# GpSimd's weight splits one operation a step, released beside VectorE's reads of PSUM

**Profile.** How to read it: one execution, slowest core, us unless ns; L and a number is a source line. 1 busy time by engine, 2 the same in 40 slices (tenths; PEclk the granted TensorE clock), 3 DMA queues, 4 the chain that set the end, 5 groups by cost and what they waited for, 6 DMA issues and landing times. The chain is left out here.

```text
span 1064.6 us, 13367 instructions
## 1 busy us (share of the span) xinstructions
PE 962.3 (90%) x3621; PEld 610.6 (57%) x3621; DVE 897.9 (84%) x2312; ACT 830.1 (78%) x1336; POOL 113.3 (11%) x111
## 2 busy tenths in 40 slices
PE   5799999999999999999999999998998469999993
PEld 3555555555555555555555555555555157787772
DVE  6769999999999999999999999999976457788864
ACT  4689999989999999999899998998888424544452
POOL 3200000000000000000000002003000012422333
PEclk9999999999999999999999999999999769999997
DMA  8000000000000000000020000000001000000000
GB/s 323 1 0 1 1 1 1 0 1 1 1 0 1 1 1 0 1 1 1 1 84 1 1 1 1 1 1 1 1 13 67 0 0 2 11 11 12 11 21 20
DMA packets 8185, 15.86 MB, mean 15 GB/s; under 512 B 945, under 2 KB 5425, under 8 KB 7985
## 3 DMA queue, kind: packets, MB, share of 16 engines
q1 hardware_dynamic: 7680, 14.82, 3.9%
q10 hardware_dynamic: 432, 0.20, 0.1%
HBM read 12.92 MB, written 2.10 MB: 14 GB/s over the span
## 5 line engine op out<-in xcount | busy, mean ns | idle before, releaser
L477 ACT ACTIVATE hid<-R,par 128x512 f32<-128x512 f32 x224 | 148.5, 698 | 15.5 <-PE R L677 13.6
L777 PE MATMUL Oa<-hid,wraw 128*128 128x512 f32 x256 | 133.5, 604 | 1.2
L777 PE MATMUL Ob<-hid,wraw 128*128 128x512 f32 x256 | 131.4, 596 | 0.0
L675 PE MATMUL R<-x_h,wf_h 128*128 128x512 f32 x224 | 105.7, 472 | 0.9 <-ACT hid L477 0.9
L675 PE MATMUL R<-xr_h,wqkv_h 128*128 128x512 f32 x160 | 87.6, 548 | 17.0 <-DVE cen L1506 10.3
L1121 DVE SCALAR_TENSOR_TENSOR y<-x,par,y 128x512 f32<-128x512 f32 x120 | 87.4, 747 | 11.4 <-ACT y L486 11.0
L458 ACT ACTIVATE rs<-SV,eps_ln 128x512 f32<-128x512 f32 x128 | 88.3, 690 | 10.1 <-PE SV L815 7.3
L1132 DVE TENSOR_TENSOR y_l<-y,y_h 128x512 fp32r<-128x512 f32 x128 | 94.5, 738 | 1.2
L677 PE MATMUL R<-x_h,wf_l 128*128 128x512 f32 x224 | 87.9, 393 | 0.0
L676 PE MATMUL R<-x_l,wf_h 128*128 128x512 f32 x224 | 87.9, 392 | 0.0
L463 ACT ACTIVATE rs<-rs 128x512 f32<-128x512 f32 x128 | 80.7, 630 | 1.2
(11 more groups left out here) (215 smaller groups left out, 2457.0 us busy)
## 6 DMA issues: line engine op xcount, KB each, us to landing
wraw<-w_dram SPq DMA_DIRECT2D x7, 768.0 KB, 11.7
x<-x_dram SPq DMA_DIRECT2D x8, 256.0 KB, 5.8
Q<-x_dram SPq DMA_DIRECT2D x1, 2048.0 KB, 7.6
out_dram<-reluq SPq DMA_DIRECT2D x8, 256.0 KB, 2.3
wraw<-w_dram SPq DMA_DIRECT2D x2, 512.0 KB, 4.0
wraw<-w_dram SPq DMA_DIRECT2D x1, 576.0 KB, 6.2
wraw<-row_dram SPq DMA_DIRECT2D x1, 512.0 KB, 5.3
wraw<-bias_dram SPq DMA_DIRECT2D x1, 512.0 KB, 6.2
```

The costliest lines, as they stand in the source:

```text
L477: nc.scalar.activation(hid[:, m * CH:(m + 1) * CH], HIDDEN[m][:, :], GELU, bias=param(u // 4, BF1 + m % FB)).then_inc(hid_done, 1)
L675: nc.tensor.matmul(bank, w_h, a_h, start=True, stop=False)
L777: mm = nc.tensor.matmul(O[h][:, :], raw(u // 4, WF2 + j * P, P), hid[:, m * CH:(m + 1) * CH], start=(j == 0), stop=(j == FB - 1))
```

**Timings so far.**

- median of 3 runs: 1067.29 us
- the profiled execution: 1066.67 us
- its span, from first to last instruction: 1064.6 us
- mean granted TensorE clock: 0.975 of full speed
- TensorE busy: 962.3 us (90%), 3621 matmuls
- VectorE busy: 897.9 us (84%)
- ScalarE busy: 830.1 us (78%)
- GpSimd busy: 113.3 us (11%), 111 instructions

**Reference program.**

```python
def _block(x, p):
    ...
    q = jnp.einsum('nld,da->nla', x, Wq) + bq
    ...
    Q = jax.nn.elu(q) + 1.0
    K = jax.nn.elu(k) + 1.0
    KV = jnp.einsum('nsh,nsh->nh', K, v)
    Ksum = jnp.sum(K, axis=1)
    Z = 1.0 / (Q * Ksum[:, None, :] + EPS_Z)
    V = Q * KV[:, None, :] * Z
    attn = jax.nn.gelu(jnp.einsum('nla,ad->nld', V, Wo) + bo)
    x = _layernorm(attn + residual, ln1_s, ln1_b)
    residual = x
    h = jax.nn.gelu(jnp.einsum('nld,df->nlf', x, Wf1) + bf1)
    ff = jax.nn.gelu(jnp.einsum('nlf,fd->nld', h, Wf2) + bf2)
    x = _layernorm(ff + residual, ln2_s, ln2_b)
```

**Patch.** GpSimd's program gets a `step` of its own in the attention loop. In step s it first waits for `xl_done[1]` of unit s - 3, second half (from s = 3 on), and then does one of the four operations of a split: layer l's four operations come in steps 4l - 4 to 4l - 1. From s = 21 on it waits a second time in each step, for `xh_done[0]` of unit s - 1, first half, and then does one part of the expert preparation; centring and scaling of w1 are cut into halves. The casts of the bias (`high_bias`, step 29) and one subtraction (`low_bias(1)`, step 30) stand behind the first wait, all other parts behind the second.

For that, five of the six expert loads are issued after layer 3 instead of layer 4, in another order, and the sixth, `on_g` and `on_b`, at the old place with a semaphore `on_loaded`; they lie 1024 columns lower in `wraw`. `prepare_mean` goes to the head of step 20. `add_on_b` loses a wait that is always fulfilled.

```diff
-        on_g = raw_part(7 * EW, P)
-        on_b = raw_part(7 * EW + P, P)
+        on_g = raw_part(6 * EW, P)
+        on_b = raw_part(6 * EW + P, P)
...
+        on_loaded = sem("on_loaded")
...
-            last = 5 * 4 - 1
-            sp.wait_ge(wqkv_set, 5)
-            sp.wait_ge(wf_set, 5)
-            sp.wait_ge(wo_mm, upto(last, 1))
-            sp.wait_ge(wf2_mm, upto(last, 1))
+            def wait_for_layer(l):
+
+                last = 4 * l + 3
+                sp.wait_ge(wqkv_set, l + 1)
+                sp.wait_ge(wf_set, l + 1)
+                sp.wait_ge(wo_mm, upto(last, 1))
+                sp.wait_ge(wf2_mm, upto(last, 1))
+
+
+            wait_for_layer(3)
             sp.dma_start(w1, w1_in).then_inc(moe_loaded, 16)
+            sp.dma_start(g_all, row_in[0:1, 0:EW].to_broadcast([P, EW])).then_inc(moe_loaded, 16)
+            sp.dma_start(moe_small[:, :], moe_in).then_inc(moe_loaded, 16)
+            sp.dma_start(b_raw, bias_in).then_inc(moe_loaded, 16)
             sp.dma_start(w2, w2_in).then_inc(moe_loaded, 16)
-            sp.dma_start(g_all, row_in[0:1, 0:EW].to_broadcast([P, EW])).then_inc(moe_loaded, 16)
-            sp.dma_start(b_raw, bias_in).then_inc(moe_loaded, 16)
-            sp.dma_start(wraw[:, 7 * EW:7 * EW + 2 * P],
-                         row_in[0:1, EW:].to_broadcast([P, 2 * P])).then_inc(moe_loaded, 16)
-            sp.dma_start(moe_small[:, :], moe_in).then_inc(moe_loaded, 16)
+            wait_for_layer(4)
+            sp.dma_start(wraw[:, 6 * EW:6 * EW + 2 * P],
+                         row_in[0:1, EW:].to_broadcast([P, 2 * P])).then_inc(on_loaded, 16)
...
             def prepare_turned(s):
-                pe.wait_ge(w1c_set, 1)
+                pe.wait_ge(w1c_set, 2)
...
             def prepare_mean():
-                dve.wait_ge(moe_loaded, 16 * 6)
+                dve.wait_ge(moe_loaded, 16 * 5)
...
-                if s == UNITS - 6:
+                if s == UNITS - 12:
                     prepare_mean()
...
-            def split_weights(l):
-
-                pool.wait_ge(wrest_loaded[l - 1], 16)
-                if l >= 2:
-                    pool.wait_ge(kvq_mm, 3 * upto(4 * (l - 2) + 3, 1))
-                nc.gpsimd.tensor_copy(wqkv_h[l % 2][:, :], raw(l, 0, QKV)).then_inc(wqkv_high, 1)
-                pool.wait_ge(wqkv_high, l + 1)
-                nc.gpsimd.tensor_tensor(wqkv_l[l % 2][:, :], raw(l, 0, QKV), wqkv_h[l % 2][:, :].bitcast(F32),
-                                        ALU.subtract).then_inc(wqkv_set, 1)
-                if l >= 2:
-                    pool.wait_ge(wf1_mm, hid_upto(4 * (l - 2) + 3, 2 * FB - 1))
+            def split_weights(l, part):
+
+                if part == 0:
+                    pool.wait_ge(wrest_loaded[l - 1], 16)
+                    if l >= 2:
+                        pool.wait_ge(kvq_mm, 3 * upto(4 * (l - 2) + 3, 1))
+                    nc.gpsimd.tensor_copy(wqkv_h[l % 2][:, :], raw(l, 0, QKV)).then_inc(wqkv_high, 1)
+                elif part == 1:
+                    pool.wait_ge(wqkv_high, l + 1)
+                    nc.gpsimd.tensor_tensor(wqkv_l[l % 2][:, :], raw(l, 0, QKV), wqkv_h[l % 2][:, :].bitcast(F32),
+                                            ALU.subtract).then_inc(wqkv_set, 1)
+                elif part == 2:
+                    if l >= 2:
+                        pool.wait_ge(wf1_mm, hid_upto(4 * (l - 2) + 3, 2 * FB - 1))
+                    else:
+                        pool.wait_ge(wf_high, 1)
+                    nc.gpsimd.tensor_copy(wf1_h[l % 2][:, :], raw(l, WF1, FB * P)).then_inc(wf_high, 1)
                 else:
-                    pool.wait_ge(wf_high, 1)
-                nc.gpsimd.tensor_copy(wf1_h[l % 2][:, :], raw(l, WF1, FB * P)).then_inc(wf_high, 1)
-                pool.wait_ge(wf_high, l + 1)
-                nc.gpsimd.tensor_tensor(wf1_l[l % 2][:, :], raw(l, WF1, FB * P), wf1_h[l % 2][:, :].bitcast(F32),
-                                        ALU.subtract).then_inc(wf_set, 1)
-
-            EH = "p (e h) -> p e h"
-
-            def prepare():
-
-                pool.wait_ge(moe_loaded, 16 * 6)
+                    pool.wait_ge(wf_high, l + 1)
+                    nc.gpsimd.tensor_tensor(wf1_l[l % 2][:, :], raw(l, WF1, FB * P), wf1_h[l % 2][:, :].bitcast(F32),
+                                            ALU.subtract).then_inc(wf_set, 1)
+
+
+            def two_experts(w, n):
+                return w[:, half(n)].rearrange("p (e h) -> p e h", e=2)
+
+            def centre_w1(n):
+                pool.wait_ge(prep, 3)
+                nc.gpsimd.tensor_tensor(two_experts(w1c, n), two_experts(w1, n),
+                                        w1_mean[:, 2 * n:2 * n + 2].unsqueeze(2).to_broadcast([P, 2, H]),
+                                        ALU.subtract).then_inc(w1c_set, 1)
+
+            def set_zeros_and_rn_b():
+                pool.wait_ge(moe_loaded, 16 * 5)
+                pool.wait_ge(on_loaded, 16)
                 nc.gpsimd.memset(std_parts, 0.0).then_inc(zeros_set, 1)
                 nc.gpsimd.tensor_copy(rn_b_all, moe_small[:, 1:2].to_broadcast([P, P])).then_inc(rn_b_set, 1)
-                pool.wait_ge(prep, 3)
-                nc.gpsimd.tensor_tensor(w1c.rearrange(EH, e=EXPERTS), w1.rearrange(EH, e=EXPERTS),
-                                        w1_mean.unsqueeze(2).to_broadcast([P, EXPERTS, H]),
-                                        ALU.subtract).then_inc(w1c_set, 1)
+
+            def split_rw():
                 nc.gpsimd.tensor_copy(rw_h[:, :], rw).then_inc(rw_set, 1)
                 pool.wait_ge(rw_set, 1)
                 nc.gpsimd.tensor_tensor(rw_l[:, :], rw, rw_h[:, :].bitcast(F32), ALU.subtract).then_inc(rw_set, 1)
-                pool.wait_ge(w1c_set, 1)
-                nc.gpsimd.tensor_tensor(w1, w1c, g_all, ALU.mult).then_inc(w1c_set, 1)
+
+            def scale_w1(n):
+                pool.wait_ge(w1c_set, 1 + n)
+                nc.gpsimd.tensor_tensor(w1[:, half(n)], w1c[:, half(n)], g_all[:, half(n)],
+                                        ALU.mult).then_inc(w1c_set, 1)
+
+            def high_bias():
 
                 pool.wait_ge(wf1_mm, hid_upto(4 * 6 + 3, 2 * FB - 1))
                 for n in range(2):
                     nc.gpsimd.tensor_copy(b_all[n][:, :], b_raw[:, half(n)]).then_inc(b_set, 1)
-                for n in range(2):
-                    pool.wait_ge(b_set, 2 + n)
-                    nc.gpsimd.tensor_tensor(b_all[n][LOW_ROWS, :], b_raw[LOW_ROWS, half(n)],
-                                            b_all[n][LOW_ROWS, :].bitcast(F32), ALU.subtract).then_inc(b_set, 1)
+
+            def low_bias(n):
+                pool.wait_ge(b_set, 2 + n)
+                nc.gpsimd.tensor_tensor(b_all[n][LOW_ROWS, :], b_raw[LOW_ROWS, half(n)],
+                                        b_all[n][LOW_ROWS, :].bitcast(F32), ALU.subtract).then_inc(b_set, 1)
+
+            def high_w1():
+
                 pool.wait_ge(b_set, 4)
-
                 pool.wait_ge(kvq_mm, 3 * upto(UNITS - 2, 1))
-                pool.wait_ge(w1c_set, 2)
+                pool.wait_ge(w1c_set, 4)
                 nc.gpsimd.tensor_copy(w1_h, w1).then_inc(w1_set, 1)
+
+            def low_w1():
                 pool.wait_ge(w1_set, 1)
                 nc.gpsimd.tensor_tensor(w1_l, w1, w1_h.bitcast(F32), ALU.subtract).then_inc(w1_set, 1)
 
                 pool.wait_ge(kvq_mm, 3 * (2 * UNITS))
                 nc.gpsimd.memset(std_all.bitcast(F32), 0.0).then_inc(zeros_set, 1)
+
+
+            def step(s, p, attends, feeds, ends, closes):
+                if 3 <= s < UNITS - 1:
+                    pool.wait_ge(xl_done[1], upto(s - 3, 1))
+                if s < UNITS - 4:
+                    split_weights(s // 4 + 1, s % 4)
+                if s == UNITS - 3:
+                    high_bias()
+                if s == UNITS - 2:
+                    low_bias(1)
+                if UNITS - 11 <= s < UNITS:
+                    pool.wait_ge(xh_done[0], upto(s - 1, 0))
+                if s in (UNITS - 11, UNITS - 10):
+                    centre_w1(s - (UNITS - 11))
+                if s == UNITS - 9:
+                    set_zeros_and_rn_b()
+                if s == UNITS - 8:
+                    split_rw()
+                if s in (UNITS - 7, UNITS - 6):
+                    scale_w1(s - (UNITS - 7))
+                if s == UNITS - 3:
+                    low_bias(0)
+                if s == UNITS - 2:
+                    high_w1()
+                if s == UNITS - 1:
+                    low_w1()
 
...
-                pool.wait_ge(moe_loaded, 16 * 6)
...
-            for l in range(1, LAYERS):
-                split_weights(l)
-            prepare()
+            run(step)
```

More of the change, by code:

```diff
@@ L127, in build @@
         masks = sb("masks", [P, 2 * EXPERTS * EXPERTS])
-        rn_b_all = raw_part(7 * EW + 2 * P, P)
-        std_parts = raw_part(7 * EW + 3 * P, TILES * SROWS)
+        rn_b_all = raw_part(6 * EW + 2 * P, P)
```

(1 more changed line is left out.)

**Predicted.** TensorE, fed by VectorE, nearly fills a clean step; GpSimd delays VectorE's SBUF-to-SBUF operations. 9.1 + 1.1 + 2.6 + 1.5 = 14.3 off 1066.67 gives 1052.4, plus 0.6 for the median: 1053.0, range 1050.8 to 1056.5.

**After the run.** New time over old: 0.9862, so faster.

The changed kernel takes 1052.10 us (median of 4 runs, 1052.01 to 1054.04) against 1066.97 before, a ratio of 0.9862 with a 95% interval of 0.9845 to 0.9879. That is 14.9 us faster; the forecast was 1053.0, in a range of 1050.8 to 1056.5. The profiled execution took 1052.19, with a span of 1050.1 against 1064.6.

A forecast was written before the change was run, and what follows sets the result against it.

The forecast's parts named there:

- The six wf steps: Even steps 4 to 24 with a `wf` split at their end: 26.17 falls to 24.65, 1.52 each, 9.1 us in all.
- The `wqkv` splits at 0: Six `wqkv` splits move too; their longer `x_l` was already hidden, so 0, at most a gain of 0.2 us.
- Steps 26, 28 and 29: Expert preparation (w1's centring and scaling, bias operations, w1's cast and subtraction) leaves these steps: gains of 1.1, 2.6 and 1.5 us.
- The subtraction in step 31 at nothing: w1's subtraction of 2.73 beside `x_l` costs nothing, VectorE waiting 4.22 for TensorE's gram product; uncovered, up to 2.7.
- `prepare_mean` moved at 0: From the head of step 26 to that of step 20: its 1.1 us cost moves along, so 0.
- The loads: Five expert loads issued in step 17, awaited in step 20, 60 us later; the sixth has 40 us: 0.
- The first steps at 0: Layer 1's `wf_l` leaves `expk`, but attention waits for ScalarE's `rz`: 0, at most a gain of 1.07 us.
- more than the sum: Rival: the first steps give 1.07 and the `wqkv` splits 0.2, for 1051.7 us; chance 0.05.
- The sum: Whole kernel: 9.1 + 1.1 + 2.6 + 1.5 = 14.3 us gained, forecast 1053.0; chance 0.75.
- The first rival: Second run of PSUM reads too short: three GpSimd operations reach into `x_l`, 1.2 to 2.1 us, about 1055; chance 0.13.
- The second: Rival: GpSimd holds up VectorE's PSUM reads after all; at full price a loss of 19.2 us, 1086.5; chance 0.04.
- The third: Rival: the waits are already fulfilled, GpSimd's operations fall anywhere in a step, time stays near 1067; chance 0.03.

The follow-up runs named there:

- the splits alone: The kernel before with only the weight splits cut into four, one a step behind `xl_done[1]`; preparation, loads and `prepare_mean` as before: 1057.84 us, ratio 0.9913.
- The kernel without the release: The changed kernel without either of the two waits that place GpSimd (`xl_done[1]` and `xh_done[0]`): 1066.18 us, ratio 0.9991.
- four in one: The changed kernel with all four operations of a layer's split behind one release, in an odd step: 1055.54 us, 3.4 above the changed kernel.
- the doubled work: The changed kernel with a second, unused 512-column subtraction behind the split in steps 5 to 15: 1051.38 us, with the changed kernel at 1051.82.
- the shifts: The changed kernel with four or ten unused fills of a tile on VectorE ahead of everything: 1052.34 and 1059.86 us, one execution each.

**Why the prediction was right, point by point.**

*The six wf steps.* Expected 24.65 each and 9.1 us. The changed kernel's six are 24.61 to 24.67, 9.1 less in all than before, and the splits alone gave 9.1 of median.

*The `wqkv` splits at 0.* Right: step 6 takes 24.66 before and after.

*Steps 26, 28 and 29.* Expected 1.1, 2.6 and 1.5; they went from 25.74, 27.23 and 25.33 to 24.64, 24.65 and 23.81, which is 1.10, 2.58 and 1.52. The sizes behind these terms were off without harm: a half of the multiplication took 1.29 for the 1.45 that I had, a half of the centring 1.04 for 0.95, and each bias subtraction 1.28 or 1.29 for 1.61.

*The subtraction in step 31 at nothing.* Right, though the cover was nearly used up. The timelines of VectorE and GpSimd in the changed kernel, where the earlier trace rows had 4.22:

```profile
772.36 2.96 DVE L1183 SCALAR_TENSOR_TENSOR x_l<-x,par,x_h 128x512 fp32r<-128x512 f32 x1
775.25 0.15 DVE L1199 COPY prep_small<-R 128x4 f32<-128x4 f32 x1
776.41 0.69 DVE L1202 CAST xr_h<-Oa 128x512 fp32r<-128x512 f32 x1 [1.01 <-PE Oa L844]
```

```profile
772.41 2.37 POOL L1635 TENSOR_TENSOR xr_l<-wraw,xr_h 128x1024 fp32r<-128x1024 f32 x1 [21.43 <-DVE x_h L1176]
```

`x_l` took 2.96, 2.2 longer than clean, and VectorE still waited 1.01 for TensorE. The kernel without the release has this subtraction in step 29 and the same 24.40 in step 31: the delay costs nothing. That kernel also shows how wide the cover is while TensorE's clock stays whole:

```profile
790.98 0.69 DVE L1202 CAST xr_h<-Oa 128x512 fp32r<-128x512 f32 x1 [3.21 <-PE Oa L844]
```

The 4.22 from which I took the cover is 1.0 longer; it was read in a step 31 in which TensorE's clock fell, as shown under the sum. 3.21 was still enough for 2.2, but not by as much as I thought.

*`prepare_mean` moved at 0.* Right: step 25 fell from 24.94 to 23.81, step 19 rose from 23.81 to 24.92.

*The loads.* The first was issued at 437.05, 7.8 after the start of step 17, and no instruction of step 20 waited for a DMA: step 20 took 24.66.

*The first steps at 0.* Right: step 3 starts at 90.03 for 90.05, so *more than the sum* did not come either. `expk` fell from 1.49 to 0.42, and the attention's wait for `rz` rose from 0.39 to 1.44 in its place:

```profile
31.36 0.42 DVE L1068 TENSOR_SCALAR expk<-expk 128x512 f32<-128x512 f32 x1
...
35.22 1.41 DVE L1114 SCALAR_TENSOR_TENSOR V<-Q,kv,rz 128x512 f32<-128x512 f32 x2 [1.44 <-ACT rz L448]
```

*The sum.* The predicted steps gave 14.3 of the loop's 15.35 (the start of step 34 went from 842.88 to 827.53). The other 1.0 is step 31, and the expert part gave 0.85 back, so that the span fell by 14.5. Neither was in the prediction; that they all but cancel is luck. The windows view of the clock, step 31 before and then two stretches inside it:

```profile
783.84:809.24 25.40, 23.11 (x80) 13.57 (x80) 17.60 (x30) 20.58 (x31) 0.00 (x0) 0.93 0.23 83
783.84:785.84 2.00, 1.25 (x5) 0.71 (x5) 1.67 (x3) 1.32 (x2) 0.00 (x0) 1.00 0.00 0
785.84:789.84 4.00, 4.00 (x8) 1.77 (x7) 1.63 (x4) 1.94 (x4) 0.00 (x0) 0.57 0.00 0
```

The same two stretches of step 31 after:

```profile
769.49:771.49 2.00, 1.25 (x5) 0.71 (x5) 1.67 (x3) 1.32 (x2) 0.00 (x0) 1.00 0.00 0
771.49:775.49 4.00, 3.58 (x17) 2.12 (x16) 3.84 (x4) 2.89 (x5) 2.83 (x2) 1.00 0.00 0
```

Before, the granted clock stood at half (1.2 instead of 2.4 GHz) for some 3.4 of these 4 us (that is what a mean of 0.57 comes to); after, it stayed whole. What TensorE did in the 2 us ahead of it was the same in both, 5 matmuls in 1.25 us of busy time. At the start of the expert part the clock is at half in both; before, it rose for a while in between, after, it did not. Two stretches of 8 us at the same distance from step 34, before and after:

```profile
855.88:863.88 8.00, 3.60 (x10) 2.15 (x9) 3.96 (x33) 1.50 (x4) 2.37 (x3) 0.71 0.00 0
```

```profile
840.53:848.53 8.00, 4.29 (x10) 2.50 (x9) 4.04 (x33) 1.50 (x4) 2.32 (x3) 0.50 0.00 0
```

*The first rival* (a run that is too short) has a mechanism that exists, as four in one shows, but its premises did not hold: of the 36 operations that `xr_l` or `x_h` released from step 3 to step 31, 35 start 0.06 to 0.09 after the event and one, the bias's first cast, 0.25; and `low_bias(0)` kept 0.34 of margin. In the first run a delay of 0.56 is absorbed; what an overhang in the second run costs, no run tests. *The second* (PSUM reads held up) is refuted by the doubled work. The reading of the Trainium skill's GPSIMD Engine Reference, section Architecture, taken alone, by which both SBUF ports of a GpSimd core are shared with VectorE and so also a PSUM read's writes would collide, is not what the runs show. *The third* (no alignment) is refuted by the starts of GpSimd's operations, and the kernel without the waits shows what it would have been.

**What to carry to other kernels.**

If the operations of an engine that works little lengthen some instructions of one that works all the time and not others, as GpSimd's do with VectorE here, the place of its operations in the busy engine's step is worth more than their length: here 25 us of work (six pairs of 1.93, and 5.33, 4.57 and 3.77) cost 14 us in one place and nothing that shows in another, and a semaphore of the busy engine is enough to set the place. Find the place by comparing one instruction with and without the neighbour in the timeline, and price a collision only after looking for the wait behind it. And where a kernel has a thin stretch of TensorE work, look at the granted clock there before crediting a microsecond to the change.

**What the runs showed that I had not expected.**

Collisions hold up both engines: a GpSimd operation that meets VectorE's SBUF work showed 1.80 for 1.02 and 1.30 for 0.50, while VectorE lost 0.71 and 0.19. A step could take 0.56 us of delay on VectorE, at the end of its first run, without growing at all. And the sum of step 31 and the expert part lay between 245.2 and 247.3 us over twelve profiled executions of programs that do the same work there, with step 31 at 24.4, 25.4, 25.7 or 25.9. That is 0.2% of the kernel, and the granted clock goes with it, though not all of the spread in the expert part was traced to the clock. What decides on which side it falls stays open; the shifts show that it can change with no operation moved against the others.
